# A state-space convolution in 128-row products over block-wise x, with its state sums on TensorE

**Trace summary.** The page is one execution under the profiler, slowest core; times in us unless marked ns, Lnnn a source line. Parts: engine busy times, 40 slices in busy tenths (PEclk is TensorE's granted clock), DMA queues, the critical chain, the costliest instruction groups (busy, mean ns, idle before and its releaser), DMA issues.

```text
span 295.0 us, 5573 instructions; the slowest of 8 cores (286.8 to 295.0 us)
## 1 busy us (share of the span) xinstructions
PE 244.8 (83%) x2196; PEld 152.7 (52%) x2196; DVE 185.4 (63%) x433; ACT 138.4 (47%) x239; POOL 73.0 (25%) x110
## 2 busy tenths in 40 slices
PE   6544766947998879969989989897999997999990
PEld 6424534734555423323333423264878885888880
DVE  1669969943469676945887899965348962031126
ACT  4201264495550646527989578746563111121121
POOL 8900091032000061101111112200561341053221
PEclk9965597798997979977999999999999999999996
DMA  6332007017232155554417427800000000000002
GB/s 150 104 78 72 4 9 40 0 25 192 99 87 84 57 174 113 127 169 142 146 32 247 153 85 272 286 3 4 2 4 0 2 0 6 0 2 0 0 0 71
DMA packets 13606, 22.44 MB, mean 76 GB/s; under 512 B 3463, under 2 KB 9767, under 8 KB 13575
## 3 DMA queue, kind: packets, MB, share of 16 engines
q10 hardware_dynamic: 4672, 11.78, 12.6%
q1 hardware_dynamic: 7815, 10.01, 12.6%
q0 software_dynamic: 1088, 0.22, 1.7%
HBM read 18.94 MB, written 3.13 MB: 75 GB/s over the span
## 4 chain that ended last, share of the span: by engine, by line
PE 63%; DVE 14%; ACT 9%; issue 8%; DMA 5%; ACTq 1%; DVEq 0%
PE psum L1665 20%; PE psum L1281 7%; PE psum L1298 7%; PE psum L1240 6%; PE psum L1720 5%; ACT probabilities L1111 3%; PE psum L851 3%; PE psum L575 3%; PE psum L807 3%; DMA d_fa_reward_by_group<-in_conv_rows 3%; PE psum L1756 2%; DMA q_rows<-minus_max_rows 2%; PE psum L819 2%; DVE ln_stats L479 1%; PE psum L586 1%
## 5 line engine op out<-in xcount | busy, mean ns | idle before, releaser
L1111 ACT ACTIVATE probabilities<-psum 128x1024 f32<-128x1024 f32 (+3 forms) x72 | 51.0, 741 | 27.4 <-PE psum L1281 26.3
L1161 DVE CUSTOM_DVE_ANT_0 x<-psum,causal_mask 128x410 bf16<-128x410 f32 x64 | 39.7, 634 | 16.4 <-PE psum L1240 16.3
L1164 DVE TENSOR_REDUCE max_partial<-psum 128x1 f32<-128x512 f32 (+1 forms) x48 | 29.7, 618 | 9.1 <-PE psum L1240 8.7
L1240 PE MATMUL psum<-k_rows_early,q_rows 100*128 100x154 bf16 (+2 forms) x128 | 31.6, 303 | 3.5 <-DVE max_partial L1161 2.0
L1050 POOL TENSOR_SCALAR_AFFINE_SELECT probabilities<-probabilities 128x256 f32<-128x256 f32 x32 | 13.9, 435 | 70.8 <-ACT probabilities L1111 70.7
L123 POOL TENSOR_TENSOR gated_low<-gated_raw,gated_high 128x512 fp32r<-128x512 f32 x14 | 18.1, 1290 | 45.8 <-DVE gated_high L1622 25.2
L1298 PE MATMUL psum<-probabilities,v_rows 128*32 128x512 f32 (+3 forms) x288 | 28.5, 469 | 0.2
L1281 PE MATMUL psum<-q_rows,k_rows_early 103*128 103x512 bf16 (+1 forms) x80 | 24.9, 397 | 3.8 <-DMA q_rows<-minus_max_rows 2.4
L1665 PE MATMUL psum<-gelu_low,h_T_rounded 128*128 128x512 f32 x64 | 25.0, 391 | 1.7 <-ACT gelu_raw L1513 1.7
L1665 PE MATMUL psum<-gated_low,h_T_rounded 128*128 128x512 f32 x64 | 25.1, 393 | 0.1
L1665 PE MATMUL psum<-gelu_high,h_T_rounded 128*128 128x512 f32 x64 | 25.0, 390 | 0.0
(11 more groups left out here) (236 smaller groups left out, 506.5 us busy)
## 6 DMA issues: line engine op xcount, KB each, us to landing
h_T_raw<-in_h_T ACTq DMA_DIRECT2D x16, 512.0 KB, 4.3
w_T_raw<-in_w_T ACTq DMA_DIRECT2D x6, 512.0 KB, 5.5
k_scratch<-parts SPq DMA_DIRECT2D x4, 384.0 KB, 3.8
x<-in_x SPq DMA_DIRECT2D x1, 1024.0 KB, 7.9
q_scratch<-parts SPq DMA_DIRECT2D x2, 384.0 KB, 7.6
k_rows_early<-k_scratch SPq DMA_DIRECT2D x3, 252.0 KB
q_rows<-q_scratch SPq DMA_DIRECT2D x3, 192.0 KB
k_rows_late<-k_scratch SPq DMA_DIRECT2D x3, 192.0 KB
```

The costliest lines, as they stand in the source:

```text
L1111: act.activation(PR[:, gs % RPS, pr, :, off:512], m.ps[:, b0:b0 + 2, off:512], ACT.Exp).then_inc(e_dn, 1)
L1161: v.tensor_tensor_reduce(masked[k % 2][:, 0:width], bank, m.mask[:, mask:mask + width], 1.0, LOWEST, ALU.add, ALU.max, mxp[:, h, tiles, c] ...
L1164: v.tensor_reduce(mxp[:, h, tiles, c], bank.rearrange("p (a b) -> p a b", a=number), AX_X, ALU.max).then_inc(red, 1)
L1240: mm = nc.tensor.matmul(m.ps[:, bank, col:col + kn], Q[0:MASKED, HG * n + h, P * i:P * i + P], keys(m, MASKED, HG * n + h, k0, kn), start= ...
```

**Old kernel.**

| what | value |
|---|---|
| time, median of 3 runs | 296.47 us (296.07 to 297.73) |
| profiled execution | span 295.0 us on the slowest core; cores 286.8 to 295.0 us |
| busy shares | PE 83%, DVE 63%, ACT 47%, POOL 25% |
| Toeplitz products on PE (L541) | 5.97 to 9.49 us and 11.35 to 12.32 us |
| x has landed | by 9.18 us (the next load is issued then) |
| D/fa/reward rows have landed (DMA) | 10.03 us |
| Toeplitz with D complete on DVE (L425) | 15.87 us |
| chunk sums start on PE (L560) | 16.02 us |
| 32-row products on PE (L575) | 21.22 to 34.76 us |
| carried states on PE (L586) | 34.76 to 39.05 us |
| first LayerNorm starts on DVE (L479) | 41.94 us |
| context projection starts on PE (L807) | 42.82 us |
| first deviation of the second LayerNorm on ACT (L381) | 47.21 us |

**Computes.**

```python
powers = jnp.exp(k_idx[:, None] * (delta[0] * A)[None, :])       # 1024 x 64
K = jnp.einsum('ln,dn->ld', powers, C)                           # a kernel of 1024 per channel
y = causal_conv(u, K)                                            # by FFT
y = y + u * D
y = ifft(fft(y) * freq_align + reward)                           # reward ends up in token 0
y = (y - mean) / sqrt(var + LN_EPS) * gamma + beta
x = layernorm(x + y)
```

**Patch.** The rows of the Toeplitz tile are now (state-of-half j, half) interleaved, so that one product of all 128 rows builds a block for two groups. `x_by_chunk` is copied four times, each copy times a 0/1 column for its group, into `x_by_chunk_in_blocks`; 64 products of 128 rows by 128 columns then convolve four groups at once. TensorE sums x from the tile's start to each chunk's end (up to 128 rows), so that VectorE steps no chunk states; the state before the tile is added by products of its own. `u * D * freq_align` and `x + beta` are computed on GpSimd, and VectorE adds the first of them as it evicts the four banks. The rows of D, freq_align and reward are loaded by SyncE behind x.

```diff
 sync:
+        sp.dma_start(rows3[:, 0:2, :], a["conv_rows"][D_ROW:FA_ROW + 1].partition_broadcast(P)).then_inc(dr_ld, 16)
+        sp.dma_start(rows3[0:1, REWARD, :], a["conv_rows"][REWARD:REWARD + 1]).then_inc(dr_ld, 16)
...
 gpsimd (ahead of head_select, which comes last now):
+        gp.wait_ge(xc_cp, QT)
+        gp.wait_ge(v_dn, 4)
+        for g in GP_BLOCKS:                      # (2, 3)
+            gp.tensor_scalar(XCB[:, :, g, :], XC[:, :, :], in_group[:, g:g + 1], None, ALU.mult).then_inc(blocks, 1)
+        gp.tensor_tensor(dfa[:, :], rows3[:, D_ROW, :], rows3[:, FA_ROW, :], ALU.mult).then_inc(xd_rd, 1)
+        gp.tensor_tensor(XD[:, :, :], X[:, :, :], dfa[:, :].unsqueeze(1).to_broadcast([P, NT, D]), ALU.mult).then_inc(xd_rd, 1)
+        gp.tensor_tensor(XB[:, :, :], X[:, :, :], ln_rows[:, 1, :].unsqueeze(1).to_broadcast([P, NT, D]), ALU.add).then_inc(xb_rd, 1)
+        gp.wait_ge(w_ld, 64)
...
+            split_low(gp, high[:, :, :], low[:, :, :], raw[:, :, :]).then_inc(m.wsp, 2)
...
 scalar:
+        for bank in (1, 3):
+            act.wait_ge(tz_mm, bank + 1)
+            act.activation(*toeplitz(bank), ACT.Copy).then_inc(tz_cp, 1)
...
+        for g in ACT_BLOCKS:                     # (0, 1)
+            act.activation(XCB[:, :, g, :], XC[:, :, :], ACT.Copy, scale=in_group[:, g:g + 1]).then_inc(blocks, 1)
...
-        for b in (1, 3):
-            to, of = conv_out(b)
-            act.wait_ge(y_mm, b + 1)
-            act.activation(to, of, ACT.Copy).then_inc(y_ac, 1)
 vector:
-        v.tensor_tensor(DD[:, :, :], same[:, :].unsqueeze(1).to_broadcast([P, CD, C]),
-                        dfa[:, :].unsqueeze(2).to_broadcast([P, CD, C]), ALU.mult).then_inc(v_dn, 1)
...
-            v.tensor_tensor(TZ[:, :, ls], m.ps[:, bank, :].rearrange("p (l d) -> p d l", l=per), DD[:, :, ls],
-                            ALU.add).then_inc(tz_cp, 1)
+        for bank in (0, 2):
+            v.wait_ge(tz_mm, bank + 1)
+            v.tensor_copy(*toeplitz(bank)).then_inc(tz_cp, 1)
+        for n, r in enumerate((3, 0, 1, 2)):
+            v.wait_ge(part_mm, n + 1)
+            times_c(v, r).then_inc(part_rd, 1)
...
-            step(CP[:, r], CP[:, r - 1], whole[:, 0:1], CP[:, r]).then_inc(sp_dn, 1)
...
-        for r in range(1, QT):
-            step(SR[:, r], SR[:, 0], whole[:, r - 1:r], CP[:, r - 1]).then_inc(cs_rd, 1)
...
+        v.wait_ge(xd_rd, 2)
+        for c in range(BANKS):
+            v.wait_ge(y_mm, c + 1)
+            v.tensor_tensor(Y[:, :, :].rearrange("p t (g c d) -> p c t g d", g=QT, c=BANKS)[:, c],
+                            m.ps[:, Y_BANK + c, :].rearrange("p (d g t) -> p t g d", d=DB, g=QT),
+                            XD[:, :, :].rearrange("p t (g c d) -> p c t g d", g=QT, c=BANKS)[:, c],
+                            ALU.add).then_inc(y_ad, 1)
 tensor:
+        for l in range(C):
+            for s in range(2):
+                bank, first = TZ_BANK + l // (C // BANKS), CD * (l % (C // BANKS))
+                mm = nc.tensor.matmul(m.ps[2 * C * s:2 * C * s + 2 * C, bank, first:first + CD],
+                                      window[:, C - 1 - l:2 * C - 1 - l, :].rearrange("p j h -> p (j h)"), cta[:, CD * s:CD * s + CD],
+                                      start=True, stop=True, tile_position=(0, 2 * C * s))
...
+            for h in range(2):
+                for s in range(2):
+                    rows, g = slice(C * r, C * r + C), 2 * h + s
+                    mm = nc.tensor.matmul(m.ps[2 * C * s:2 * C * s + 2 * C, XC_BANK + r, :], spread[rows, r, 1 - h:1 - h + 2 * C],
+                                          X[rows, :, CD * g:CD * g + CD], start=(h == 0), stop=(h == 1),
+                                          tile_position=(C * r, 2 * C * s))
...
+        def sums(r):
+            rows = slice(0, C * r + C)
+            for tg in range(2):
+                for h in range(2):
+                    mm = nc.tensor.matmul(m.ps[NS * h:NS * h + NS, P_BANK[r] + tg, :], prev[rows, r, :],
+                                          X[rows, 4 * tg:4 * tg + 4, HD * h:HD * h + HD], start=True, stop=True,
+                                          tile_position=(0, NS * h))
+            mm.then_inc(part_mm, 1)
...
+        sums(3)
+        sums(0)
+        pe.wait_ge(xc_cp, QT)
+        sums(1)
+        sums(2)
+        pe.wait_ge(blocks, QT)
+        pe.wait_ge(part_rd, 2)
-        for i in range(CD):
-            for g in range(QT):
-                d, rows = (i + DB * g) % CD, slice(C * g, C * g + C)
-                mm = nc.tensor.matmul(m.ps[rows, d // DB, C * (d % DB):C * (d % DB) + C], TZ[rows, d, :], XC[rows, d, :],
-                                      start=True, stop=True, tile_position=(C * g, C * g))
+        for i in range(DB):
+            for c in range(BANKS):
+                d, first = DB * c + i, QT * C * (i % (DB // BANKS))
+                mm = nc.tensor.matmul(m.ps[C * c:C * c + C, S1_BANK + i // (DB // BANKS), first:first + QT * C], TZ[:, d, :],
+                                      XCB[:, d, :, :].rearrange("p g l -> p (g l)"),
+                                      start=True, stop=True, tile_position=(0, C * c))
...
+        def carried(phase, r):
+            for i in range(2):
+                for h in range(2):
+                    half, c = slice(NS * h, NS * h + NS), 2 * (h ^ phase) + i
+                    if r:
+                        mm = nc.tensor.matmul(y_bank(c)[C * r:C * r + C, 2 * h:2 * h + 2], up[half, 0:C],
+                                              CP[half, r - 1, :, DB * c:DB * c + DB, :],
+                                              start=(phase == 0), stop=False, skip_group_check=True, tile_position=(NS * h, C * r))
+                    else:
+                        mm = nc.tensor.matmul(y_bank(c)[:, 2 * h:2 * h + 2], up[half, :], SR[half, :, DB * c:DB * c + DB, :],
+                                              start=False, stop=False, skip_group_check=True, tile_position=(NS * h, 0))
+            return mm
+        for phase in range(2):
+            for r in range(1, QT):
+                mm = carried(phase, r)
+            mm.then_inc(carry, 1)
+            pe.wait_ge(carry, 2 + phase)
+        pe.wait_ge(cs_rd, 2)
+        for phase in range(2):
+            carried(phase, 0).then_inc(carry, 1)
+            pe.wait_ge(carry, 4 + phase)
...
```

More of the change, by code:

```diff
@@ L135, in convolution @@
     big, small = Area(nc, m.arena), Area(nc, m.attention_work)
[L136 to L143, removed]
+    XCB = big.take("x_by_chunk_in_blocks", [P, CD, QT, C])
+    transposed = Area(nc, big.next - 4 * CD * C)
+    S1 = transposed.take("by_chunk", [P, DB, QT, QT, NT])
+    transposed = Area(nc, big.next - 4 * CD * C)
+    CP = big.take("sums_to_chunk_end_times_c", [P, QT, 2, CD, NT])
+    SR = big.take("tile_states_times_c", [P, 2, CD, NT])
     R0 = big.take("pair_states_part", [P, 2, CD, NO])
     R = big.take("pair_states", [P, 2, CD, NO])
-    Y = big.take("conv_out", [P, NT, D])
-    XB = big.take("x_with_beta", [P, NT, D])
+    first = big.next
+    TZ = big.take("toeplitz", [P, CD, C])
+    Y = Area(nc, first).take("conv_out", [P, NT, D])
+    first = big.next
+    XC = big.take("x_by_chunk", [P, CD, C])
+    XB = Area(nc, first).take("x_with_beta", [P, NT, D])
+    XD = big.take("x_times_d_fa", [P, NT, D])
+    rows3 = big.take("d_fa_reward_rows", [P, 3, D])
+    dfa = big.take("d_times_fa", [P, D])
     m.c = big.split("context_t", [2, P + HG * TAIL_PAD])
@@ L151, in convolution @@
     m.x1l = transposed.take("x1t_low", [P, 2, L], F32R)
-    assert transposed.next <= m.rest
+    m.rest = transposed.next
     m.select = small.take("head_select", [P, 2, 3, HG, TR], BF16)
@@ L157, in convolution @@
     ln_rows = small.take("layer_norm_rows", [P, 2, D])
[L158 to L161, removed]
+    reward2 = small.take("reward_of_first_tiles", [1, D, 2])
+    spread = small.take("even_and_odd_rows", [P, QT, 2 * C + 1])
+    in_group = small.take("one_in_rows_of_group", [P, QT])
     up_row = small.take("one_to_tile_end", [P, P])
@@ L164, in convolution @@
     to_end = small.take("to_chunk_end", [P, QT])
[L165 to L168, removed]
+    window = small.take("powers_window_by_half", [P, 2 * C - 1, 2])
+    up = small.take("powers_in_tile", [P, P])
+    prev = small.take("powers_to_chunk_end", [P, QT, NS])
     e_col = small.take("exp_alog_col", [P, 1])
@@ L193, in convolution @@
     v_dn = sem("kernel_step_done")
[L194 to L197, removed]
+    tz_mm = sem("toeplitz_bank_done")
+    tz_cp = sem("toeplitz_bank_copied")
+    part_mm = sem("sums_to_chunk_end_done")
+    part_rd = sem("sums_times_c")
     xc_mm = sem("x_by_chunk_moved")
     xc_cp = sem("x_by_chunk_copied")
-    sp_dn = sem("part_state_step")
+    blocks = sem("x_block_ready")
+    xd_rd = sem("d_times_fa_then_x_times_it")
     sv = sem("pair_state_step")
     sx = sem("tile_sums_selected")
-    cs_rd = sem("chunk_states_ready")
-    carry = sem("carried_states_done")
```

(132 more changed lines are left out.)

64 lines of the change are left out of this document (16 added, 48 removed).

**Outcome.** New time over old: 1.068, so slower.

The changed kernel takes 316.12 us (median of 4 runs, 315.22 to 317.18) against 296.27 us: a ratio of 1.068, 95% interval 1.062 to 1.073. It is 20 us slower.

A forecast was written before the change was run, and what follows sets the result against it. A chain of small steps up to the first LayerNorm was taken to set the time; that LayerNorm would start 4 us earlier, GpSimd limiting the gain, and 3.5 us would reach the end: 293.0 us, range 289.6 to 297.0.

The forecast's parts named there:

- States and sums near 35 us: Before the first LayerNorm: products end near 28, states and sums near 35, LayerNorm starts near 38 instead of 41.9 us.
- GpSimd's durations: GpSimd before the first LayerNorm: two blocks at 3.5 us each, ending near 23 us; D and beta 5.5 us each.
- `context_t_low`: On GpSimd, behind D, beta and the splits: ready near 40.5 instead of 42.8 us, still ahead of its use on ScalarE.
- TensorE's terms: Before the first LayerNorm, full-clock estimates for moving x, sums, products, carried states and reward, at about 420 ns per 512-column record.
- Sums: TensorE's sums: rise from 2.8 to 6.7 us at full clock, as only two tiles run at a time.
- eviction with D: Eviction of the banks with the D term: rises from 1.3 to 2.7 us, all on VectorE.
- products: TensorE's Toeplitz products: fall from 13.5 to 3.4 us at full clock, four side by side, ending near 28 us.
- Moving x: TensorE, ahead of the sums: rises from 1.1 to 4.3 us, because its halves accumulate in one place.
- The carried states: On TensorE, before the first LayerNorm: fall from 4.2 to 3.4 us at full clock.
- the reward: On TensorE, alongside the carried states: adds 0.9 us at full clock.
- The rival, a clock that halves before the sums: Sums, products and carried states double, LayerNorm starts near 47.7 us, time 302 us; any slower outcome given 0.2.
- Everything moves with x1: Behind the first LayerNorm: all later stages shift with x1, and 3.5 us of the gain reach the end.

The follow-up runs named there:

- e2: The changed kernel with the D and beta terms computed by VectorE instead of GpSimd, which keeps its two blocks; 304.31 us, ratio 1.023 to the original kernel.
- e3: The changed kernel with the D and beta terms on VectorE and all four blocks made by ScalarE, nothing new on GpSimd; 295.40 and 296.86 us.
- e5: The kernel with nothing new on GpSimd, plus 97 one-column products (194 instructions) on TensorE ahead of the 128-row products; 294.63 us, ratio 0.991 to the original kernel.
- e4: The changed kernel with 241 one-column products added on TensorE ahead of the 128-row products, restoring its earlier instruction count; 317.73 us.
- e1: The changed kernel with GpSimd's D and beta terms begun only after VectorE's state steps and reward rows; 303.89 us, ratio 1.023 to the original kernel.

**Why the prediction was wrong.**

The forecast was 293.0 us, in a range of 289.6 to 297.0; the kernel took 316.12 us instead of 296.27.

The main cause: GpSimd's new work stops VectorE. The change gives GpSimd four new instructions of 4.7 to 5.4 us each. Three of them, and behind them the old split of the projection weights (3.8 us), run beside VectorE's small state steps, and a step that starts beside one of them is held until that GpSimd instruction has ended: a pair-state step of 0.45 us took 4.60. The last of the steps, the reward rows, ended at 42.7 us, and TensorE, done with its products at 32.0, waited 10.9 us for it. With the D and beta terms alone held back until those steps were over, same work on the same engine, the first LayerNorm moved from 55.0 to 41.7 us and the kernel took 303.9 us. With those terms on VectorE it took 304.3 us, and with all four blocks on ScalarE as well 295.4 and 296.9 us. So the two terms cost about 12 of the 20 us, and the two blocks about 8; part of the 8 is that the blocks came late, as the products started at 25.8 us with them and at 22.3 without.

The traces show which steps are held: they have two SBUF inputs or are `tensor_scalar` on SBUF, and the four long ones end 0.25 to 0.5 us behind a GpSimd instruction, while products that read PSUM kept 0.69 us each beside the first block and the D term. Why one engine waits for the other, no run shows.

Point by point:

- **States and sums near 35 us: this step failed.** The forecast let TensorE's carried states follow the products at once. VectorE's eight state steps, for which the carried states wait, stand in its sum at nothing. That would have held at the durations of a trace in which GpSimd was idle while they ran: with nothing new on GpSimd they ended at 25.6 us, ahead of the products' end at 27.7. But GpSimd's cost was counted only as the time until its results are there, and the cost to its neighbour was left out. Beside GpSimd's work the steps ended at 42.7 us, TensorE's states and sums at 52.5, and the first LayerNorm came at 55.0, not 38.
- **GpSimd's durations.** A block was put at 3.5 us, which no trace shows (at the forecast's own 2.7 ns per element, 2,048 elements make 5.5), and took 5.43; the products started at 25.8 instead of 23 us. The D and beta terms were put at 5.5 us and took 4.9 and 4.7; `context_t_low` was ready at 42.1 us, forecast 40.5, and delayed nothing, as argued.
- **TensorE's terms were right in part.** Sums 7.5 us (forecast 6.7), eviction with D 2.5 (2.7), products 6.2, at 0.50 from 25 to 30.9 us (3.4 at full clock, with half clock allowed for). Moving x took 2.0 us, not 4.3: its 32 records of 600 ns each overlapped more than in the forecast, where two halves that accumulate in one place take turns, which no run shows; nor does one test that only two tiles of the sums run at a time. The carried states took 5.8 us and the reward 1.9, at a clock of 0.50 until 48 us and of 1.00 behind, against 3.4 and 0.9. With nothing new on GpSimd the LayerNorm came at 37.5 us, where the forecast had it near 38. That is close in part by luck: the blocks came from ScalarE there, moving x was 2.3 us shorter than forecast, and states and reward together were 1.3 us longer.
- **The rival, a clock that halves before the sums, did not happen.** The clock was at 1.00 through the sums (15 to 20 us). It fell to 0.50 near 24 us (the mean from 20 to 25 us is 0.91), within the 5.7 us in which TensorE waited for GpSimd's blocks, so the delay came first.
- **"Everything moves with x1" missed 4.3 us.** The first feed-forward layer, untouched, took 19.4 us instead of 15.1 in the median, and 19.1 us or more on every core. TensorE has 962 instructions fewer ahead of it; two records into the layer it now stands 2.5 us, and the records behind run at a clock of 0.55 (217 to 222 us). Adding 964 idle instructions ahead brought the layer back to 15.1 us, and 194 to 15.8, without the gap on any core: the place of the layer in TensorE's program decides. That the gap is a wait for instructions is inferred from the transfer of instructions that starts with it; before, such a transfer started 0.6 us into the layer and nothing stood.

With both losses taken away (nothing new on GpSimd, and 194 idle instructions ahead of the products) the kernel takes 294.6 us, 0.991 of before (0.988 to 0.995): the restructured TensorE part is a small gain, which the choice of engine for its side work turned into a loss of 20 us. That the second loss reaches the time in full wasn't shown: 294.6 stands against only two runs, 295.4 and 296.9 us, without the padding.

**What to carry to other kernels.**

Before work goes to an idle GpSimd, list the VectorE instructions that will run beside it. Here those of the state steps, with two SBUF inputs or `tensor_scalar` on SBUF, waited for whole GpSimd instructions: a chain of eight short steps that takes 4.3 us with nothing new on GpSimd took 21 us beside four GpSimd instructions of 3.8 to 5.4 us. Put such work beside VectorE work that reads PSUM (0.69 us a product here, with GpSimd at work or not), or behind the chain (303.9 us instead of 316.1), or on VectorE and ScalarE (295.4 and 296.9 us). After a change of some hundred instructions, compare the untouched stages too: their place in the instruction stream has moved. Here, with 962 fewer ahead, one took 19.4 us instead of 15.1.

**What the runs showed of the hardware.**

- The wait goes both ways. Where VectorE's 2.28 us sum of two SBUF tiles had started first (before, e2, e3 and e5, all cores), GpSimd's split of the projection weights took 4.17 to 4.77 us and ended 3.3 us behind that sum; with no VectorE instruction beside it (e4) it took 3.43 or 3.44, and beside evictions of PSUM and the LayerNorm's statistics (e1) 3.42 to 3.45.
- A GpSimd instruction that writes only can hold up VectorE as well: beside a fill of 2,304 bfloat16 columns (3.73 to 5.75 us) after's `z_row` took 1.54 us; before, it ran when that fill was over, in 0.35. Beside the next fill of before (5.40 to 7.46 us) `c_times_fa`, a product of two SBUF operands, was not held on the slowest core (0.28 us); on core 6, where it stood behind a held `z_row` (2.84 us), it took 2.67. `z_col`, one column, took 0.21 us beside after's fill.
- Not every VectorE instruction that reads SBUF waits: before, two of the LayerNorm statistics ran beside GpSimd's `context_t_low` (41.51 to 42.77 us) and took 0.41 and 0.43 us, against a mean of 0.41.
- 482 one-column float32 records took TensorE 25.9 us at a clock of 0.50, 54 ns each, with no idle time between them; a transfer of instructions started every 6.1 to 6.9 us on that core. The 32-row products of before went faster while they ran (128 records in 1.93 us, 15 ns each), and stood: gaps of 1.5 to 2.4 us on "issue" after each 128 or so records, with a transfer every 3.5 to 4.4 us. The 64 products of 128 rows ran without a gap (128 records in 6.2 us).
